# Half the columns in the first Fourier product, the rest by sum and difference on GpSimd

### What does this kernel compute?

```python
def block(x, wq, wk, wv, wo, w_re, w_im, bias):        # x: (2, 2048, 256) float32
    xn = layernorm(x)
    # attention: 16 query heads, 4 key/value heads, head dimension 16, rotary, causal
    att = softmax(causal(rope(xn @ wq) @ rope(xn @ wk).T / sqrt(16))) @ (xn @ wv) @ wo
    # Fourier mix: fft over the 256 features, a sparse complex 256x256 matrix, real part of the inverse
    mix = real(ifft(fft(xn) @ (w_re + 1j * w_im))) + bias
    return x + att + mix
```

### Which lines change?

The cosine's columns k and 256-k are equal and the sine's are opposite. `dft_first` now forms the cosine part for columns 0 to 128 (129 columns) and the sine part for columns 1 to 127 (127 columns), each in its own place of the bank, instead of their sum for all 256. ScalarE copies the two parts to a new tile, `even_odd`. A new GpSimd job, `unfold`, writes their sum to columns 1 to 127 of `uT` and their difference to columns 255 to 129, and copies columns 0 and 128. `unfold` is put into GpSimd's order at the place of `dft_first` in the plan. The tables come by two loads, each of its half of the columns.

```diff
+    DFT_LOADS = 4
@@ decode()
+            if kind == "d1":
+                pool.append(("unfold",))
             if letter in "NFMO" or letter == "X" and job[1] >= LATE:
                 pool.append(job)
@@
-        dft_sb = sb("dft_sb", [P, 2, KC, D], fp32)
+        cos_sb = sb("cos_sb", [P, KC, HN + 1], fp32)
+        sin_sb = sb("sin_sb", [P, KC, HN - 1], fp32)
+        even_odd = sb("even_odd", [P, KC, D], fp32)
@@ sync
-            sp.dma_start(dft_sb[:, :, :, :], dft.rearrange("m (c p) n -> p m c n", p=P)).then_inc(S["dft_in"], 16)
+            sp.dma_start(cos_sb[:, :, :], dft[0, :, 0:HN + 1].rearrange("(c p) n -> p c n", p=P)).then_inc(S["dft_in"], 16)
+            sp.dma_start(sin_sb[:, :, :], dft[1, :, 1:HN].rearrange("(c p) n -> p c n", p=P)).then_inc(S["dft_in"], 16)
@@ gpsimd
             def fold():
-                pool.wait_ge(S["dft_in"], 48)
+                pool.wait_ge(S["dft_in"], 16 * DFT_LOADS)
...
+            def unfold():
+                pool.wait_ge(S["s_free"], S_AT["d1",] + 1)
+                even, odd = even_odd[:, :, 0:HN + 1], even_odd[:, :, HN + 1:D]
+                nc.gpsimd.tensor_tensor(uT[:, :, 1:HN], even[:, :, 1:HN], odd, ALU.add).then_inc(S["unfolded"], 1)
+                nc.gpsimd.tensor_tensor(uT[:, :, D - 1:HN:-1], even[:, :, 1:HN], odd, ALU.subtract).then_inc(S["unfolded"], 1)
+                nc.gpsimd.tensor_copy(uT[:, :, 0:HN + 1:HN], even[:, :, 0:HN + 1:HN]).then_inc(S["unfolded"], 1)
@@ scalar, copy_first
-                nc.scalar.activation(uT[:, :, :], full(job).rearrange("p (c d) -> p c d", c=KC), ACT.Copy).then_inc(S["s_free"], 1)
+                nc.scalar.activation(even_odd[:, :, :], full(job).rearrange("p (c d) -> p c d", c=KC), ACT.Copy).then_inc(S["s_free"], 1)
@@ tensor, dft_first
-                    for f in range(2):
+                    for f, waves, first, w in ((0, cos_sb, 0, HN + 1), (1, sin_sb, HN + 1, HN - 1)):
                         for d in range(KC):
-                            last = mm(bank[:, c * D:(c + 1) * D], wf[:, f, d, c * P:(c + 1) * P], dft_sb[:, f, d, :],
-                                      start=(f == 0 and d == 0), stop=(f == 1 and d == KC - 1))
+                            last = mm(bank[:, c * D + first:c * D + first + w], wf[:, f, d, c * P:(c + 1) * P], waves[:, d, :],
+                                      start=(d == 0), stop=(d == KC - 1))
@@ dft_second
-                pe.wait_ge(S["s_free"], S_AT["d1",] + 1)
+                pe.wait_ge(S["unfolded"], 3)
```

More of the change, by code:

```diff
@@ L274, in attention_fourier_block @@
             "x_rest", "const_in", "wk_in", "wq_in", "wv_in", "wo_in", "dft_in", "bias_in", "own_in",
-            "ident_ready", "pool_made", "dve_made", "folded", "limited", "masked",
+            "ident_ready", "pool_made", "dve_made", "folded", "unfolded", "limited", "masked",
             "bn_ready", "stat_ready", "var_ready", "rstd_ready", "power_made", "xn_ready", "late_ready",
@@ L456, in _ @@
                     fold()
+                elif job[0] == "unfold":
+                    unfold()
                 elif job[0] == "own":
```

### Where does the old version spend its time?

The page is one execution under the profiler, slowest core; times in us unless marked ns, Lnnn a source line. Parts: engine busy times, 40 slices in busy tenths (PEclk is TensorE's granted clock), DMA queues, the critical chain, the costliest instruction groups (busy, mean ns, idle before and its releaser), DMA issues.

```text
span 149.0 us, 4912 instructions; the slowest of 8 cores (147.4 to 149.0 us)
## 1 busy us (share of the span) xinstructions
PE 141.1 (95%) x2052; PEld 99.1 (66%) x2052; DVE 110.2 (74%) x167; ACT 101.3 (68%) x203; POOL 63.7 (43%) x116
## 2 busy tenths in 40 slices
PE   5997998999999999999999999999999999999981
PEld 5953485776666676676676576666766777677750
DVE  2646979999989997999998999965999971120021
ACT  3025366732939877885786955997887898999900
POOL 7812150569996999447007500192047010470000
PEclk9999599999999999999999999999999999999999
DMA  4799999400000000000000001000100000010001
GB/s 138 172 255 295 292 276 319 117 4 2 2 5 2 4 4 2 4 0 4 0 7 0 4 0 36 5 7 0 37 4 0 4 4 2 4 37 4 4 0 35
DMA packets 7077, 7.81 MB, mean 52 GB/s; under 512 B 1040, under 2 KB 5776, under 8 KB 7056
## 3 DMA queue, kind: packets, MB, share of 16 engines
q1 hardware_dynamic: 7056, 7.51, 17.8%
HBM read 6.92 MB, written 0.52 MB: 50 GB/s over the span
## 4 chain that ended last, share of the span: by engine, by line
PE 81%; DVE 6%; DMA 5%; issue 2%; ACT 2%; SPq 2%; POOL 1%; DVEq 0%; POOLq 0%
PE psO L885 23%; PE ps L837 15%; PE ps L853 12%; PE ps L868 5%; DMA x_sb<-x_keys 5%; PE ps L939 3%; PE ps L762 3%; PE ps L930 3%; PE ps L747 2%; PE ps L767 2%; PE ps L900 2%; PE ps L840 1%; PE ps L808 1%; PE ps L919 1%; PE ps L909 1%
## 5 line engine op out<-in xcount | busy, mean ns | idle before, releaser
L663 DVE TENSOR_REDUCE pmax<-ps 128x2 f32<-128x1024 f32 (+1 forms) x64 | 71.0, 1154 | 4.0 <-PE ps L837 2.1
L837 PE MATMUL ps<-k_st,q_st 64*128 64x512 f32 (+3 forms) x160 | 34.9, 428 | 0.7 <-ACT q_st L516 0.6
L853 PE MATMUL ps<-q_st,k_st 64*128 64x512 f32 (+3 forms) x108 | 26.6, 398 | 0.0
L532 ACT ACTIVATE prob<-ps 128x512 f32<-128x512 f32 (+3 forms) x44 | 21.4, 535 | 5.4 <-PE ps L853 4.9
L837 PEld LDWEIGHTS ps<-k_st,q_st 64*128 64x128 f32 x160 | 16.3, 186 | 8.1 <-issue 3.1
L532 ACT ACTIVATE x_sb<-ps 128x512 f32<-128x512 f32 (+3 forms) x36 | 17.4, 548 | 2.3 <-PE ps L853 2.1
L885 PE MATMUL psO<-prob,v_sb 128*17 128x128 f32 (+3 forms) x576 | 18.4, 265 | 0.0
L853 PEld LDWEIGHTS ps<-q_st,k_st 64*128 64x128 f32 x108 | 14.3, 185 | 4.5 <-issue 1.4
L885 PEld LDWEIGHTS psO<-prob,v_sb 128*17 128x17 f32 x576 | 13.2, 97 | 5.7 <-issue 3.4
L448 POOL TENSOR_SCALAR x_sb<-x_sb 128x256 f32<-128x256 f32 x12 | 4.8, 402 | 25.4 <-ACT x_sb L532 19.9
L540 ACT ACTIVATE prob<-ps 128x1024 f32<-128x1024 f32 x14 | 14.2, 1036 | 1.9 <-PE ps L868 1.9
(11 more groups left out here) (94 smaller groups left out, 249.4 us busy)
## 6 DMA issues: line engine op xcount, KB each, us to landing
x_sb<-x_keys SPq DMA_DIRECT2D x3, 512.0 KB, 8.0
turns<-rope SPq DMA_DIRECT2D x4, 256.0 KB, 6.2
turns<-rope SPq DMA_DIRECT2D x8, 128.0 KB, 6.8
w<-w_freq SPq DMA_DIRECT2D x1, 516.0 KB, 7.9
x_sb<-x_keys SPq DMA_DIRECT2D x2, 256.0 KB, 3.0
dft_sb<-dft SPq DMA_DIRECT2D x1, 512.0 KB, 8.1
xo<-x_own SPq DMA_DIRECT2D x1, 512.0 KB, 9.8
out_rows<-xo SPq DMA_DIRECT2D x4, 128.0 KB, 1.7
```

The lines of the kernel that those rows point to most:

```text
L532: nc.scalar.activation(prob_slot(g)[:, h, 0:w], bank[:, 0:w], ACT.Exp).then_inc(S["s_free"], 1)
L663: nc.vector.reduce_max(flat[:, :, at], two[:, :, 0:w], AX.X).then_inc(S["a_free"], 1)
L837: last = mm(two[:, h, at:at + w], q_st[half(h), p, b * CT + t, :, :].rearrange("j r q -> j (r q)"), k_st[half(h), p, first:first + w], sta ...
L853: mm(bank[:, 0:R * w], k_st[half(h), p, t * P:(t + 1) * P], q_st[half(h), p, b * CT + s0 // QT:(b + 1) * CT, :, :].rearrange("j t r q -> j ...
```

### How long did it take before?

| | before |
|---|---|
| time, median of 3 (lowest to highest) | 151.55 us (151.44 to 152.80) |
| profiled execution: its own time | not given apart from the three above |
| its span, slowest core (all cores) | 149.0 us (147.4 to 149.0 us) |
| granted TensorE clock, mean of each core | 0.987 (core 0) to 1.000 |
| TensorE matmul (PE), busy | 141.1 us, 95% |
| VectorE (DVE), busy | 110.2 us, 74% |
| ScalarE (ACT), busy | 101.3 us, 68% |
| GpSimd (POOL), busy | 63.7 us, 43% |

### What did the forecast say?

The prediction took TensorE to bound the kernel, VectorE close behind. Its sum was +2.2 us for late transposes, less some 0.3 us of VectorE slack, plus the chance of a lower clock: 153.6 us, range 151.6 to 155.4.

### Faster or slower?

New time over old: 1.0272, so slower.

The changed kernel took 155.37 us (median of 4, 155.04 to 155.59) beside 151.5 us for the kernel before (150.79 to 152.8, 4 executions): a ratio of 1.0272, interval 1.0224 to 1.032. By the ratio it is slower by 4.1 us (the medians differ by 3.9 us).

The account below looks back on a forecast made before the run.

Parts of the forecast that it names:

- the direction: Time of the whole kernel: slower than before, with chance 0.70 of slower by over 1%.
- the late tile: Last chunk's normalisation on GpSimd: its last tile reaches TensorE's transposes at 42.2 us, the normalisation having ended at 39.03 before.
- TensorE bounds the kernel here: From 29 to 44 us the chain of waits runs over TensorE's lines, the first Fourier product with 3.46 us.
- The product shrinks by 1.28 us, and that is on the path: First Fourier product on TensorE: sixteen records of 0.136 us take 2.18 us, so 1.28 us goes from the path.
- GpSimd's three operations take 1.5 us, and the normalisation ends near 42.2 us: GpSimd ahead of the last normalisation: two operations of about 0.65 us and a 0.2 us copy; end 42.2, not 39.03.
- The transposes end 2.2 us late: TensorE's last transposes: the five left after the last tile end near 42.9 us instead of 40.67, 2.2 us late.
- Some 0.3 us of slack on VectorE gives time back: VectorE behind the late transposes: some 0.3 us of slack is taken off the 2.2 us delay.
- The chance that the gap lowers the clock: TensorE's 3.5 us gap may lower the granted clock; added to the sum as a chance, with no size stated.
- The masks come later, but ahead of their readers: GpSimd's masks move by 3 us and should still be ahead of their readers.

### Why was the prediction wrong?

The prediction had the direction and the late tile right, and gave 153.6 us, 151.6 to 155.4. The kernel took 155.37 us, just inside; but the ratio of 1.0272 puts the change at 4.1 us, twice the 2.05 us that were forecast. The price of the lower clock was nearly missing. **The main cause of the loss is the order of GpSimd's work: the sum and difference, which wait for the first product's copy, stand ahead of the last chunk's normalisation, on which TensorE's transposes depend. TensorE stands still, and then its clock falls to half.** With the same operations put behind the normalisation the kernel took 150.98 us, 0.9986 of the time before.

- *TensorE bounds the kernel here.* Only half right. With the halved product alone, the time is 0.9986 of before (0.9955 to 1.0016), and TensorE meets waits of 0.25 us for VectorE's rotation and 0.58 us for the transfer of the row maxima. Behind the busy engine on the chain of waits a second chain stood hidden, a little later.
- *The product shrinks by 1.28 us, and that is on the path.* It shrank more, from 3.46 to 1.80 us (0.11 us a record, not 0.136), but nearly nothing of it reached the transposes: they began at 39.30 us, not at the 38.4 us forecast. This step was wrong as well, but it isn't what made the forecast too low, as the late tile sets the time there anyway. It did shorten GpSimd's wait: the sum and difference with the full product took 157.22 us, against 155.37 us for the whole change.
- *GpSimd's three operations take 1.5 us, and the normalisation ends near 42.2 us.* It ended at 41.9 us, by errors that cancel: the product ended earlier, the two tensor operations took 1.09 and 1.17 us instead of 0.65, and the normalisation 4.84 us instead of 5.31.
- *The transposes end 2.2 us late.* Confirmed as far as the late tile goes: with the standstill filled by other products, cores that keep their clock (mean of 0.992 or more) span 150.4 us against 148.1, 2.3 us more; counted from the start of the product, 2.4 us.
- *Some 0.3 us of slack on VectorE gives time back.* Wrong. The rotation was 4.76 us late and the end of the span 4.8 us; the delay is carried whole through the remaining 100 us, in which TensorE is busy for 98.94 us of the stretch from 50 to 150 us.
- *The chance that the gap lowers the clock.* This is the term that was mis-sized and the step that failed. It was named, but it entered the sum with next to nothing: the parts without it are 1.9 us, and the forecast was 2.05 us, so it was given 0.15 us. The clock fell in every execution: none of the 32 cores' means is above 0.989, where 130 of 152 are at 0.992 or more in the kernel before. On the profiled core it cost 2.8 us, between the medians of the eight cores 2.3 us: the granted clock was 0.50 from 42 to 48 us, and the projection's two groups of products took 1.86 and 1.74 us instead of 1.01 and 1.09. With the standstill filled the clock stayed at 1.00 in these microseconds, though the tile came as late. In the measured time of the slowest core the difference is 1.0272 less 1.015, 1.8 us, with wide intervals (1.0224 to 1.032 and 1.0081 to 1.022).
- *The masks come later, but ahead of their readers.* Confirmed: no row of TensorE's waits names them, and with the sum and difference behind the normalisation they were 1.5 us late at no cost.

The Trainium skill, TensorE: Matmul & The Clock Gate, section "HAM oscillation — how this bites in real kernels", describes a wait between bursts that returns TensorE to half rate, so that the next burst starts slow. The trace agrees: after 0.37 us of work in two microseconds, between two waits of 0.87 us, the granted clock was 0.50, and the work behind paid for it.

What stays open: on one core the loss is 2.4 us for the late tile and 2.3 us for the clock, but how the 4.1 us of the slowest core of eight divide isn't known to better than some tenths; with the standstill filled, the three executions compared spread from 152.53 to 154.1 us.

### What carries over to other kernels?

On an engine that runs its jobs in order, a new job costs its own time and also its wait for its input, and everything behind it in the order inherits both; put it behind what others wait for, at the last place that its own reader allows. When a forecast contains a standstill of TensorE of some microseconds in a stretch where it is otherwise full, put the lower clock into the sum as a term and not as a remark: here it weighed 2.3 us on a typical core beside 2.4 us for the late tile. And before counting a shorter product as gain, look for what runs beside it: here waits for a transfer and for a bank that VectorE's rotation held took half of its place, and 0.13 us of 1.66 us was left.

### What did the runs show of the hardware?

The clock came back slowly. In the changed kernel's profiled core TensorE was busy without a break from 42 us on, and the granted clock was 0.50 until about 48.5 us (0.73 in the microsecond from 48 to 49). Six of the eight cores stayed at 0.50 for 6 us or more, the other two (spans of 152.3 and 153.5 us) for 3 to 4 us, and the second of these has another such stretch between 14 and 22 us. The standstill that came before was short: from 40 to 42 us the engine was without work for 1.6 us, in two waits. The clock did not fall at the same moment on every core: on core 6 it read 0.56 from 40.00 to 40.25 us already, when the engine had stood still since 39.6 us, and on core 0, still since 39.9 us, it read 1.00 until 41 us. Both had waited between 34 and 36 us too (1.16 us busy of the two on core 0); with the sum and difference behind the normalisation the waits there are similar (1.34 us busy, core 2), the engine is nearly always busy behind them, and the clock stays at 1.00.

GpSimd's operations took longer while VectorE worked on two operands from SBUF (from tiles, not from a bank of PSUM). The same sum took 1.09 us at 34.71 us, and 0.73 us with the sum and difference behind the normalisation (38.96 us) or beside the full product (37.19 us). VectorE's timeline of the changed kernel at that time (L653 and L655 each read two operands in SBUF):

```profile
34.54 0.68 DVE L653 TENSOR_TENSOR turn<-kq,turns 128x512 f32<-128x512 f32 x1
35.25 1.09 DVE L655 TENSOR_TENSOR turn<-turn 128x512 f32<-128x512 f32 x1
```

L655 is stretched as well: 1.09 us, against 0.69 us with the full product and the sum and difference, where GpSimd was waiting at that moment. The normalisation shows it from the other side: 5.30 us when it runs beside the rotation, 4.84 to 4.88 us when it runs behind it. The Trainium skill, SBUF — State Buffer, section "Who interferes with whom", says that a VectorE instruction with two SBUF inputs contends with a GpSimd instruction that reads SBUF; the trace agrees with these numbers.
